# Four streams of a sequence model: one program with an order per engine in place of passes

## The chip, the core and the metric

One core of one Trainium2 chip runs the program. Its engines are TensorE (PE; PEld is its load of weights), VectorE (DVE), ScalarE (ACT), GpSimd (POOL) and SyncE (SP), which issues most DMAs; each works through its own queue in order, and engines wait for one another by semaphores. The metric is the device time in microseconds of one execution, as the median of several.

## The reference

x is 16 sequences of 256 tokens with 128 numbers each. Four layers follow one another, each an attention part and a feed-forward part on normalised tokens, added to x:

```
L0: causal attention, 8 heads, with a geometric term   then 8 experts  128-512-128, one per token, gated
L1: differential attention, 32 small heads, per token  then MLP 128-512-128, then a linear of 6-bit rounded x
L2: attention of 16 heads with low-rank additions      then 14 experts 128-256-128 (Gelu), one per token
L3: causal attention, 16 heads with wide keys          then 8 experts  128-128-128, with a capacity
```

L3's capacity counts tokens over the whole batch in order, so groups of sequences pass it in order. All is float32 where not rounded on purpose.

## The kernel before, in words

The work is cut into 8 groups of 2 sequences (4 tiles of 128 tokens). A layer is a stream with its own buffers and its own banks of PSUM (`Stream`, line 95): EARLY (E, L0, 2 banks), SECOND (S, L1, 1), MID (M, L2, 2), LATE (L, L3, 3). A group goes through E, S, M, L in turn; a stream holds one group at a time.

The program is a chain of passes (lines 1919 to 1945). In a pass each stream that is in use does its layer for one group, so that group g is in E in pass g, in S in pass g+1, in M in g+2 and in L in g+3. There are 11 passes: E; ES; ESM; five times ESML (a hardware loop, `nc.Fori`, line 1930); SML; ML; L. At the end of each pass VectorE copies x from stream to stream (line 1910), and `next_turn` (line 1912) drains all engines, clears the semaphores between two barriers, and the next pass starts at nought:

```
nc.gpsimd.dma_reset(range(group_first.num, group_last.num + 1))
nc.all_engine_barrier()
nc.sync.sem_clear(range(group_first.num, group_last.num + 1))
nc.all_engine_barrier()
```

Ahead of the passes a block of its own (lines 551 to 698) loads all weights in one list (line 557), builds constants on GpSimd (the last at line 606), folds scales into weights, multiplies wide keys and queries head by head (16 heads, lines 614 to 621 and 678 to 682), and writes tables of the experts' weights to device memory. x of the first group is loaded after it (line 807).

Inside a pass each engine's part of a stream is a Python generator that yields between steps. `take_steps` (line 700) takes the steps of the streams in a written order of letters, `ORDERS` (line 170), and all five engines use the same string of letters; steps in which an engine has nothing to do are empty. The order within each engine's queue is thereby fixed when the program is built.

The steps that matter here: every stream starts with a normalisation (line 1501 takes the statistics, GpSimd the roots at 1384, line 1513 applies them). E and L then score unit by unit (matmuls at 873 to 877, maxima on VectorE 1596 and 1597, Exp on ScalarE 1220, transposes 885, values 897). M splits its queries and keys into parts, SyncE stacks them by DMA (line 780), maxima of all units are taken (954, 1622), written as rows (791), and the units scored again with Exp (965, 1257). The three streams with experts route tokens (`choose`, `find_slots`), GpSimd scatters rows by indirect DMA to device memory (1398), SyncE loads them sorted (741), and block by block of 128 rows TensorE does the first layer (1057), ScalarE its function (1295: Relu for E and L, Gelu for M), TensorE the second (1069) and VectorE adds the bias (1740). E and L have 11 blocks, M has 17. The table of a block's expert is loaded by SyncE (`fetch_table`, lines 722 to 727) into one of three places; the load for block b+3 is issued when block b is done. Rows are stored (755), gathered by GpSimd (1405), and added to x (1748), which ends the stream's round. S works on VectorE for the most part (1779 to 1821, in turn with Exp at 1332 and sums on GpSimd) and ends at line 1892.

## Time and profile before

| | us |
|---|---|
| median of three runs | 2933.23 |
| lowest, highest | 2922.3, 2940.96 |
| profiled execution, first to last instruction (span) | 2937.0 |
| its passes: preparation and E; ES; ESM | 262, 196, 272 |
| five of ESML, 730 to 2269 | 307.7 each |
| SML; ML; L | 274, 242, 152 |

The profile lists each instruction's start and duration, and what released it if its engine was idle before. Busy times of engines overlap each other. The granted clock is the share of TensorE's full speed (1.00 is 2.4 GHz, 0.50 is 1.2 GHz; numbers between are a mix over the stretch). In the rows, early_, second_, mid_ and late_ are the buffers of E, S, M and L; early_pool, mid_pool and heads_T hold the tables of the experts of E, M and L.

### The profile page before, as it was taken

The page shows a single profiled execution, that of the slowest core. Times are in us where ns is not written, and L with a number is a line of the kernel's source. Part 1 is how long each engine was busy: PE and PEld are TensorE (multiplying, and loading weights), DVE is VectorE, ACT ScalarE, POOL GpSimd, SP SyncE. Part 2 cuts the span into 40 slices and gives each one's busy share as a digit, 9 for nine tenths or more (in the row PEclk, how much of TensorE's full clock was granted, in tenths as well). Part 3 has the DMA queues.
Part 4 walks back from the last instruction along what each step waited for, and adds up shares of the span by engine and source line. Part 5 has one row for each costly group of instructions (what it writes and reads, how often), then busy time and mean ns, then how long its engine had stood idle before and what let it go on. Part 6 is the DMA issues. An engine that isn't in the chain of part 4 may idle for free. (4 is left out here: it accounts for less than half of the span.)

```text
span 2937.0 us, 40367 instructions
## 1 busy us (share of the span) xinstructions
PE 1974.8 (67%) x12945; PEld 1381.7 (47%) x12945; DVE 1762.4 (60%) x4295; ACT 1132.8 (39%) x2730; POOL 705.2 (24%) x891
## 2 busy tenths in 40 slices
PE   4555655666978677766776678658775766657593
PEld 4233353345546544564456445645464335435452
DVE  2112856685768576857687667757685777543232
ACT  0112222332555336542554256425542353234261
POOL 1000431143014411442035203530243034100101
PEclk9757566568988788887898788879787876778695
DMA  9112031034103510352026201530153103301502
GB/s 249 24 46 74 1 110 32 1 98 136 23 29 106 150 35 2 107 158 53 2 73 183 62 2 47 173 84 16 39 153 100 22 1 100 89 9 33 142 1 60
DMA packets 183309, 207.84 MB, mean 71 GB/s; under 512 B 19792, under 2 KB 148432, under 8 KB 182640
## 3 DMA queue, kind: packets, MB, share of 16 engines
q1 hardware_dynamic: 165536, 186.19, 23.1%
q0 software_dynamic: 6144, 12.60, 1.4%
q10 hardware_dynamic: 11392, 6.18, 1.0%
q8 instruction: 114, 1.87, 0.3%
q14 instruction: 123, 1.01, 0.1%
HBM read 158.39 MB, written 42.34 MB: 68 GB/s over the span
## 5 line engine op out<-in xcount | busy, mean ns | idle before, releaser
L1450 POOL TENSOR_TENSOR second_room<-second_room 128x512 f32<-128x512 f32 x32 | 47.6, 1486 | 765.1 <-ACT second_room L1332 765.0
L1220 ACT ACTIVATE late_room<-ps,late_neg_max 128x128 f32<-128x128 f32 (+1 forms) x512 | 186.9, 420 | 69.2 <-DVE late_neg_max L1597 63.8
L1622 DVE TENSOR_REDUCE mid_room<-ps 128x2 f32<-128x512 f32 x256 | 165.1, 687 | 55.2 <-PE ps L954 52.0
L1257 ACT ACTIVATE mid_room<-ps 128x512 f32<-128x512 f32 x256 | 142.9, 598 | 132.0 <-PE ps L965 131.8
L1211 ACT ACTIVATE late_room<-ps 128x384 f32<-128x384 f32 x256 | 125.9, 492 | 155.1 <-PE ps L885 151.9
L1596 DVE TENSOR_REDUCE late_neg_max<-ps 128x1 f32<-128x128 f32 x256 | 73.5, 287 | 179.7 <-PE ps L877 179.1
L1779 DVE TENSOR_TENSOR second_room<-second_room 128x1024 f32<-128x1024 f32 x128 | 163.0, 1274 | 13.2 <-ACT second_room L1332 9.7
L1057 PE MATMUL ps<-mid_pool 128*128 128x128 f32 x544 | 107.2, 328 | 87.1 <-DMA mid_pool<-moe_tables 78.0
L875 PE MATMUL ps<-late_aT,heads_T 128*128 128x256 f32 x512 | 164.1, 405 | 0.0
L1783 DVE TENSOR_REDUCE second_room<-second_room 128x256 f32<-128x1024 f32 x128 | 156.2, 1220 | 4.4
L965 PE MATMUL ps<-mid_pool 51*128 51x256 bf16 x512 | 64.7, 338 | 130.9 <-DMA mid_pool<-max_rows 62.2
L1295 ACT ACTIVATE early_room<-ps,early_pool 128x128 f32<-128x128 f32 x352 | 100.6, 373 | 122.3 <-PE ps L1057 120.0
L1295 ACT ACTIVATE mid_room<-ps,mid_pool 128x128 f32<-128x128 f32 x272 | 84.9, 363 | 143.7 <-PE ps L1057 143.3
L885 PE MATMUL ps<-ident,late_room 128*128 128x128 f32 x768 | 135.5, 288 | 5.9 <-ACT late_room L1211 5.8
L1057 PE MATMUL ps<-early_room,early_pool 128*128 128x128 f32 x704 | 124.0, 334 | 22.0 <-DMA early_pool<-moe_tables 16.2
L1211 ACT ACTIVATE early_room<-ps 128x384 f32<-128x384 f32 x128 | 62.7, 490 | 193.6 <-PE ps L885 192.5
L1057 PEld LDWEIGHTS ps<-mid_pool 128*128 128x128 f32 x544 | 86.1, 226 | 101.8 <-DMA mid_pool<-moe_tables 89.1
L1806 DVE TENSOR_TENSOR second_room<-second_room 128x1024 f32<-128x1024 f32 x64 | 130.8, 2043 | 2.7 <-POOL second_room L1468 1.2
L1057 PEld LDWEIGHTS ps<-early_room,early_pool 128*128 128x128 f32 x704 | 115.1, 246 | 27.8 <-DMA early_pool<-moe_tables 18.5
L873 PE MATMUL ps<-causal_neg,ident_bf 128*128 128x128 bf16 x384 | 91.6, 239 | 50.2 <-ACT early_room L1220 32.1
L1596 DVE TENSOR_REDUCE early_neg_max<-ps 128x1 f32<-128x128 f32 x128 | 37.0, 289 | 142.9 <-PE ps L877 142.7
L912 PE MATMUL ps<-late_aT,wide_m 128*128 128x512 f32 x256 | 120.5, 609 | 2.6 <-DVE heads_T L1584 1.8
(389 smaller groups left out, 5174.4 us busy)
## 6 DMA issues: line engine op xcount, KB each, us to landing
early_pool<-moe_tables SPq DMA_DIRECT2D x88, 578.0 KB
mid_pool<-moe_tables SPq DMA_DIRECT2D x136, 321.0 KB
heads_T<-moe_tables SPq DMA_DIRECT2D x88, 192.5 KB
mid_pool<-mid_room SPq DMA_DIRECT2D x192, 64.0 KB
mid_room<-moe_sorted_in SPq DMA_DIRECT2D x32, 256.0 KB, 3.1
moe_sorted_out<-mid_room SPq DMA_DIRECT2D x32, 256.0 KB
early_room<-moe_sorted_in SPq DMA_DIRECT2D x16, 256.0 KB, 3.1
moe_sorted_out<-early_room SPq DMA_DIRECT2D x16, 256.0 KB, 5.8
```

The source lines that it names most:

```text
L875: pe.matmul(bank[:, P:3 * P], q[:, at0 + P:at0 + 2 * P], k[:, at0:at0 + SEQ_LEN], start=True, stop=False)
L885: mm = pe.transpose(ps[:, s.last_bank, (kt + qt) * P:(kt + qt + 1) * P], probs[s][:, n % RING, qt, kt * P:(kt + 1) * P], ident[:, :])
L912: pe.matmul(ps[:, B + b % s.banks, :], weight_of(b), aT[s][:, :], start=True, stop=True)\
L1057: mm = pe.matmul(ps[:, B + b % h_banks, c * P:(c + 1) * P], table[:, c * P:(c + 1) * P], rows_T[s][:, b, :], start=True, stop=True)
L1211: act.activation(probs_T[s][:, k % (2 * QUAD), :], ps[:, s.last_bank, 0:3 * P], ACT.Copy)\
L1220: ins = act.activation(probs[s][:, n % RING, qt, 0:w], ps[:, bank, qt * P:qt * P + w], ACT.Exp, bias=neg_max[s][:, n % RING, qt:qt + 1])
L1257: act.activation(probs_T[s][:, n % (2 * QUAD), :], ps[:, B + slots.index(("unit", n)) % s.score_banks(at), :], ACT.Exp)\
L1295: ins = act.activation(hidden[s][:, b % RING, c * P:(c + 1) * P], ps[:, B + b % h_banks, c * P:(c + 1) * P], m.func, bias=tables[s][:, b % ...
L1622: dve.tensor_reduce(all_max[:, :, (h % 2 * 8 + h // 2) * GROUP_SEQS + seq], ps[:, B + n % s.banks, :].rearrange("p (q k) -> p q k", q=2), ...
L1779: link(dve.tensor_tensor(prod.rearrange("p (i j d) -> p i j d", i=n, j=DIFF_Q), q[:, i * n:(i + 1) * n, :].unsqueeze(2).broadcast_to(shape ...
L1783: tick(dve.tensor_reduce(dscores[:, i * 256:(i + 1) * 256], prod.rearrange("p (n d) -> p n d", d=DIFF_D), AX.X, ALU.add))
L1806: tell(dve.tensor_tensor(dprod[:, :, :, :], v.unsqueeze(1).broadcast_to(shape), dw[:, 0, half * n:(half + 1) * n].unsqueeze(2).broadcast_t ...
```

## The change

There is one block. Each engine has one string of letters over the whole program, of its own, and empty steps are gone. A letter takes the next step of that stream on that engine; a stream's generators for groups 0 to 7 follow one another, and P is the preparation, which is now cut into steps of its own. Nothing is cleared: semaphores count on through all groups, and a wait for the n-th signal of group g is for g times the signals per group plus n.

```
+        def nth(told, g, n):
+            return told, g * a_round[told.name] + n
...
+def take_steps(engine, programs):
+    running = {letter: itertools.chain.from_iterable(rounds) for letter, rounds in programs.items()}
+    for letter in ORDERS[engine]:
+        next(running[letter])
...
+        def steps_of(prepare, early, second, mid, late):
+            rounds = {"P": [prepare()]}
+            for s, program in ((EARLY, early), (SECOND, second), (MID, mid), (LATE, late)):
+                rounds[s.letter] = [program(g) for g in range(GROUPS)]
+            return rounds
```

x lies in a ring of five places through which a group's x stays where it is; the copies from stream to stream and L's buffer for the result are gone. SyncE loads x and the weights in the order of their use:

```
+                def load_x(g):
+                    if g >= 1:
+                        sp.wait_ge(*nth(x_here, g - 1, 16))
+                    if g >= X_RING:
+                        sp.wait_ge(*nth(x_sent, g - X_RING, 16))
+                    sp.dma_start(x_of(g), x_v[:, g * TILES:(g + 1) * TILES, :]).then_inc(x_here, 16)
+                def prepare():
+                    load_x(0)
+                    for dst, src in early_loads:
+                        sp.dma_start(dst, src).then_inc(early_here, 16)
+                    for dst, src in m0_loads:
+                        sp.dma_start(dst, src).then_inc(m0_here, 16)
+                    yield
+                    for dst, src in second_loads:
+                        sp.dma_start(dst, src).then_inc(second_here, 16)
+                    yield
...
+                def experts(s, m, g):
+                    if g == 0:
+                        sp.wait_ge(*tables_here[m])
+                    sp.wait_ge(*nth(sig("tables_known"), g, 1))
...
-        def next_turn():
-            nc.gpsimd.dma_reset(range(group_first.num, group_last.num + 1))
-            nc.all_engine_barrier()
-            nc.sync.sem_clear(range(group_first.num, group_last.num + 1))
-            nc.all_engine_barrier()
...
-        with nc.Fori(0, GROUPS - 3) as g:
-            with nc.Block(no_gpsimd_drain=True) as block:
-                group_block(block, list(STREAMS), x_v[:, bass.ds(g * TILES + 3 * TILES, TILES), :],
-                            out_v[:, bass.ds(g * TILES, TILES), :])
-            next_turn()
```

Early in TensorE's string stand preparation's products for the experts of L0 and S's rounded weight; the low-rank products of M and the 16 of L follow E's first 49 steps. The four streams' step functions are the same but for finer steps (a unit's scores, its transposes and its values are steps of their own), and octets of the attention's output are turned back one by one, not in waves. GpSimd no longer waits at the end of a round for its own scatter and gather. The old weights of steps, from which a common order came, are gone.

The strings of VectorE and ScalarE, in full (PE has 2467 letters, POOL 217, SP 468):

```
"DVE":
        "PEPEEPEEPPEPPEEEEEEEEEEEEEEEEEEEEEEEPPPPPPPPPPPPPPPPPEEEEEEEEEEEEESESESEESESESESSESESSESESSESSSSSESS"
        "SSSSSSSSESSSSSESSSEEESSESSEEESEESESESEESSSSMMEMMEMEMMMMMMEMMEMMMMMMEMMMMEMMMMEMMMMEMMMMEMMEMMESESESS"
        "SESEESESESSESSESSESSESMMSMMSSMMSSMSMESMMESSESESSESSSSSSESMSEMMESSMESMSMEMSMSMSESMEMMEEMEMSMESEMSMESM"
        "MLMLEMMEMELLLLLLLLLMMLLMMEMMLMMELMMLMMELMMLMMEMMEMMLLMMEMMLMMEMMLEMMMMLLMMLLELLSELLSELSSSSLLESSEESLS"
        "ELSSLELSLESSESLLSESMMLMLMESLLMMESSSMLLELMLMMLLESESLESSLESLEMSMSESMSSSMESMSSMSEMMSSMEELSMLSMLEEMLSMLE"
        "MSLESMLEMLESMLSSSMLSMLEMEMMMELLELLLLLLMMLMMLMMEMMEMMLLMMLMMLEMMLMMLEMMLMMLEMMLMMMMLLMMELMMLEMMLLLLLL"
        "ELESLESLSESESLELSESLSELSESLESSLSLESSELSEMMLMMSLESMMLESMLLESSMESMMLLLLESESLLESLESSLESSMSSSMLMEEMSSMEE"
        "SMSEMSMELEMLESSMLSSMMLSLSMSMSLLMMSMLSSMLESMLELMMMEMELLLLLLLMMLMMMMELMMEMMLMMMMELMMEMMLMMLMMELMMLMMEL"
        "MMELMMLMMLMMLLELLSELSLLESSLSESEESLSELSLESLSESSELSLESSLELSESLSLSSSMMLMMLESLEMMLSMLLESMSMMLLSSLLLLSSLL"
        "ESSLSELSMSESMLMESMEMMESSMSSMEMELLEEMSMELSMLEMSLEMESLMLSSSMLMSLELELMMEMEMMMEELLLLLLLLMMLMMMMELMMEMMLM"
        "MLMMELMMEMMLLMMELMMLMMLLMMMMLLMMLEMMLEMMLLESLLSLSLSLLSESLLSEESESLLESESSLESSLELSSLESSELSLMMEMMSSLSMML"
        "ESMLLESMESMMLLLLESESLLESSLESSSLESMLMSMSSEMESMEEMSSEMSMLELSMEMLELSMSSSMLMLSMLSSMLEMEMSLLLEEMMEMELLMML"
        "MEELLLLLLLLMMLMMEMMLMMELMMLEMMLLMMLMMLMMLMMLEMMLLMMEMMLLMMEMMLLMMSMMLELSELELSSLESLSLLSSLELSESLSSLESS"
        "LELSSLELSESLLSESSSESMMEMMLLESMMLLEMSESLLMLMMLESLESSESSSSEESSEESMEMLSLMEMELESMLSMSSMMSLLSSSMMLLMMSMMS"
        "LSMLEMLSMEEELEEMMLMLEMMMLLELELLLLLLLMMLMMEMMLEMMLMMLLMMLMMLMMLMMLEMMLSMMLLMMLSMMLMMSMMLLMMSMMLLSSLLS"
        "LSLSSLLSSLLSSLSLSLSLSSLLSSSSLLLLSSMMLMMLSMMLSMLSMLMMSSSSSSSSSLLLSSLSMLSMLMLSMLSMLSMSLLMMMSMLMSSMMSMM"
        "MMMMLMLMMMLLLLLLLLLLLMMLMMLLMMLMMLMMLMMLLMMLMMLMMLMMLLMMMMLLMMLMMLMMLMMLLMMLLLLLLLLLLLLLLLLLLLLMMMMM"
        "MMMMMLLLLLLLLMLMLLMMMMLMMMMMMMMMMMMLLLLLLLLLLLLLLLLLLLLLLLLLLLLLLLLLLLLLLLLLLLLLLLLLLLLLLLLLLLLLLLLL"
"ACT":
        "EEEPPEEEEEEEEEEEEEEEEEEEEEEEEEEEEEEEEEEEEEEEEEEEEEEEEEEEEEEESESSEEEEESESEEEEEEEEESESEESEEESEEEEEEEEE"
        "EEEEEEESESESSSSEESEEEMEMMEEEEEEEEMMMMMMMMMSMMSMSMMEMMEMMMEMMMMMEMMSSEMMMEMMEMMMEEMMMEMEMSMEESEMMMEEE"
        "ESEEEEEMEMEMMEMMSEMEMEMEEMEEMEMEEMESMMEEMSSMSESMSMMEMEMSEEEEEMEMMLLELLLLLLLLELELLLLLLELLELLLELLELLLL"
        "ELLLLLLLLLLLLLLMMLLMMLLMMLLLMSMMSELMMSLEMMMEMMLMMMLLMMLSMSLMMMMLLMEMMLLMMLLEMLLMMEEMMLLLSEEMLMMLESML"
        "LELELLLLEMELLLLELEMEEEMLEEEEELSEMEMLEMMEMMMEMEMEMEEMESMELEEMELLMLEMLLEMMLMLMLSMELMELSMSLSLSSLEEESEEE"
        "MMMEELLLLLLLLELEELLELLLLLLELLLLLELLLLLLLLLLLLLLLLLLMMLLMMLLMMLLMLLLMMEMMSLELMSMMSEMMMMMLLMMLLMEMMLLM"
        "MSEMSLLLMMEEMMLLMEEMMLLMMEMLELMMLESEMLLEEELLSMEELLELLELELLMLELMEELEEELEEEESMEEMLEMMMEMEMELMEEMMEMMSM"
        "LEMLLLLLEMMLMMLLSEEMMSLSLSESMSMELLEELSMEMMELLLLLLLEELLEELELELLLLLLLLLLLLLLLLLLLLMMLLMMLSMMLSLMLESMME"
        "MMEMLLLMMMMLMLMMSEMMSLLMEMMLLMEEMLLMLMEMLELMMLLMEESMMLELEMMLSLLMEEMMLELMELLLLLLEMLEELLELLLLMELLSELML"
        "LLLLLMMEEMMMELMEMELEMESMEMEEMEMEEEMELMELMLLLELMMSLLEMMELSMSLSSMSLMLLEESEEELEEEMMMEELLLLLLLLEELELELLL"
        "LLLLLLLLLLLLLLLLLLLLLLLLELLLMMESMMLSLMMSLMLMMLLMMLLLMMMLLEMMMLLSMMESMMLLEMLLMMEELMMMEEMMLLMMELELMLSM"
        "MELMMESLLMLEMMLELMEEELLMELLLLELELLMLELELMESEEELEEEEMMEMMEMLEMELMEMEMEESMMEMLLMMELLLLEMMLLMSSSMSLSMSL"
        "MELEMLEEMLEESLEEEEMMEMELLLLLLLLLELELLLLLLLLLLLLLLLLLLLLLLLLLLELLLEELLLLLSLLMMSMMSLLMMLMLELMMLLMMLLML"
        "LLMMLSEMMSLLLMEEMMLLMEMMLELMMLEMMLLEMLLSMMELLEMMSLLLMEEMMLELMMLMEEMMLMEELEEMEEEEELSEEMEMLLEEEEEMEEME"
        "EMMLLMEMSMLLLMELMEMLLMMMMLSLEEMSMSLSLESMSMMEMLELEMMSEEEEEMLEMLMLLLELLLLLLELLLLLLLLLLLLLLLLLLLLLLLLLL"
        "LSSLLSLLLLLLLLLLMMLMMLLMMLLSMSLLMMLLMMLMLLMMLLMMLLLMMMLLMMSLLMLLMMSLMMLLMMMLMMLLMLMMLMMMMMMLSMLMLMLS"
        "LLLLMLMMMLLMMLMLMMLMLSMLMSLSMSMSSMMMMMSMMMMLMLMLLLLLLLLLLLLLLLLLLLLLLLLLLLLLLLLLLLLLLLLLLLLLLLLLLLLL"
        "LLLLLLLLMMLLMMLLMMMLLMMLLMMLLMLLLMMLMMLLMLMMLMMMMMLMMMMMMMLMMMLMMMMMMMLMLLLLMLLLMMLLMMLLMMLMLMMMMMMM"
        "MMMMMMMMLLLLLLLLLLLLLLLLLLLLLLLLLLLLLLLLLLLLLLLLLLLLLLLLLLLLLLLLLLLLLLLLLLLLLLLLLLLLLLLLLLLLLLLLLLLL"
        "LLLLLL"
```

Counted from VectorE's string (letters from 0 to 1799; a round has 41 steps of E, 49 of S, 67 of M, 65 of L, 222 in all), the first and last letter of each stream's rounds:

```
group      0         1         2         3         4          5          6          7
E       1-64    65-193   195-376   380-600   602-814   818-1033  1037-1244  1251-1465
S     66-142   194-298   379-519   603-741   817-960  1043-1184  1265-1407  1469-1597
M    143-299   300-517   520-738   742-966  967-1190  1191-1415  1416-1602  1603-1734
L    301-529   530-752   753-976  977-1195 1196-1412  1417-1591  1604-1722  1735-1799
```

## Rows read from the trace of the kernel before

**Rows 1.** The page: span; busy us (share of the span) xinstructions of each engine
```profile
span 2937.0 us, 40367 instructions
PE 1974.8 (67%) x12945; PEld 1381.7 (47%) x12945; DVE 1762.4 (60%) x4295; ACT 1132.8 (39%) x2730; POOL 705.2 (24%) x891
```

**Rows 2.** Windows: stretch, us, busy us (xinstructions) per engine, PEclk, DMA share, GB/s
```profile
0.00:81.00 81.00, 30.03 (x137) 29.41 (x137) 15.52 (x71) 1.49 (x2) 7.86 (x59) 1.00 0.95 244
81.00:262.00 181.00, 96.76 (x461) 66.33 (x461) 29.53 (x112) 36.95 (x105) 11.33 (x13) 0.65 0.16 49
458.00:730.00 272.00, 173.97 (x1032) 115.21 (x1032) 178.00 (x371) 87.42 (x209) 78.69 (x92) 0.68 0.25 70
730.00:1038.00 308.00, 228.31 (x1601) 163.27 (x1601) 216.44 (x528) 142.46 (x342) 85.80 (x104) 0.82 0.27 76
2269.00:2543.00 274.00, 177.23 (x1140) 118.03 (x1140) 190.61 (x416) 104.40 (x235) 77.03 (x91) 0.74 0.21 53
2543.00:2785.00 242.00, 160.50 (x1060) 107.40 (x1060) 91.04 (x287) 90.23 (x217) 20.65 (x24) 0.75 0.24 60
2785.00:2937.00 152.00, 90.79 (x569) 62.63 (x569) 45.19 (x157) 52.56 (x131) 10.36 (x12) 0.74 0.11 30
```

**Rows 3.** Line 1914: duration ns min/median/max, first and last start us
```profile
L1914 POOLq DRAIN  x10: 256/256/321, 262.0 to 2785.5; - x10
```

**Rows 4.** M's first and last line, in pass ML, then ESML
```profile
L1501 DVE BATCH_NORM_STATS2 mid_stats<-mid_x x8: 275/276/295, 2544.2 to 2684.9; 128x6 f32<-128x128 f32 x8
...
L1748 DVE SCALAR_TENSOR_TENSOR mid_x<-mid_zz,mid_gate,mid_x x4: 344/344/350, 2783.4 to 2784.2; 128x128 f32<-128x128 f32 x4
...
L1501 DVE BATCH_NORM_STATS2 mid_stats<-mid_x x8: 276/278/295, 732.0 to 899.0; 128x6 f32<-128x128 f32 x8
...
L1748 DVE SCALAR_TENSOR_TENSOR mid_x<-mid_zz,mid_gate,mid_x x4: 347/347/352, 1033.9 to 1034.7; 128x128 f32<-128x128 f32 x4
```

**Rows 5.** E's first and last line, first pass; the last constant
```profile
L1501 DVE BATCH_NORM_STATS2 early_stats<-early_x x8: 274/276/295, 86.5 to 179.9; 128x6 f32<-128x128 f32 x8
...
L1748 DVE SCALAR_TENSOR_TENSOR early_x<-early_zz,early_gate,early_x x4: 346/346/352, 259.9 to 260.7; 128x128 f32<-128x128 f32 x4
...
L606 POOL TENSOR_SCALAR_AFFINE_SELECT before<-before x1: 429/429/429, 8.1 to 8.1; 128x196 f32<-128x196 f32 x1
```

**Rows 6.** S's first and last line in pass ES
```profile
L1501 DVE BATCH_NORM_STATS2 second_stats<-second_x x8: 275/276/294, 268.7 to 440.4; 128x6 f32<-128x128 f32 x8
...
L1892 DVE TENSOR_TENSOR second_x<-ps,second_x x1: 692/692/692, 455.7 to 455.7; 128x512 f32<-128x512 f32 x1
```

**Rows 7.** Waits, 730 to 2269: who <- what: us in all, times, longest
```profile
DVE mid_stats L1501 <- issue: 20.9, 4, 5.6
...
PE ps L1057 <- DMA mid_pool<-moe_tables: 51.9, 20, 5.4
```

**Rows 8.** Windows inside the first full pass, columns as in rows 2
```profile
750.00:810.00 60.00, 56.20 (x388) 34.11 (x387) 45.20 (x99) 34.88 (x86) 0.00 (x0) 1.00 0.13 24
810.00:830.00 20.00, 11.17 (x103) 6.75 (x103) 8.87 (x23) 6.83 (x18) 0.00 (x0) 0.78 0.02 3
830.00:970.00 140.00, 105.72 (x850) 80.31 (x848) 111.89 (x255) 78.52 (x187) 54.83 (x66) 0.82 0.32 97
970.00:1038.00 68.00, 41.90 (x223) 34.31 (x223) 33.60 (x88) 16.52 (x43) 25.07 (x29) 0.71 0.43 115
```

**Rows 9.** Groups of ScalarE: busy us, mean ns, idle us before them
```profile
L1295 ACT ACT_TABLE_LOAD x20 | 25.7, 1283 | 0.4
```

**Rows 10.** The chain that ended last: start us, us, what
```profile
2903.89 3.44 DMA heads_T<-moe_tables
...
2914.67 2.45 DMA heads_T<-moe_tables
```

More of the change, by code:

```diff
@@ L21 @@
 GROUPS = SEQS // GROUP_SEQS
+X_RING = 5
 BANK = 512
@@ L206, in sequence_model @@
+def take_steps(engine, programs):
+    running = {letter: itertools.chain.from_iterable(rounds) for letter, rounds in programs.items()}
+    for letter in ORDERS[engine]:
+        next(running[letter])
+    for letter, program in running.items():
+        assert next(program, "over") == "over", f"{engine}: {letter} has more steps than the order"
 def sequence_model(nc, a, out):
@@ L700, in take_steps @@
-        def take_steps(streams, programs):
-            letters = "".join(s.name[0].upper() for s in streams)
-            order = ORDERS[letters] if len(streams) > 1 else letters * len(WEIGHTS[streams[0]])
-            for letter in order:
-                next(programs[letters.index(letter)])
-            for program in programs:
-                assert next(program, None) is None, "a program has more steps than weights"
-        def steps(n):
-            for _ in range(n):
-                yield
@@ L1335, in second @@
-                    yield from steps(2)
-                    keep_turn(s, "diff_out", aT[s][:, :])
+                            yield
+                        act.wait_ge(*nth(dscores_ready, g, t + 1))
+                        if t >= 1:
+                            act.wait_ge(*nth(dprobs_used, g, t))
+                        act.activation(dprobs.rearrange("p i j -> p (i j)"), dscores, ACT.Exp).then_inc(dexp_ready, 1)
+                        yield
+                    keep_turn(s, g, "diff_out", aT[s][:, :])
@@ L1362, in late @@
                                                 lambda b: wide_c[:, b:b + 1])
-                    yield from experts(s, MOE3, "moe3_router")
-                programs = {EARLY: early, SECOND: second, MID: mid, LATE: late}
-                take_steps(streams, [programs[s]() for s in streams])
+                    yield from experts(s, MOE3, g, "moe3_router")
+                take_steps("ACT", steps_of(prepare, early, second, mid, late))
             @block.gpsimd
```

1419 lines of the change are left out of this document (664 added, 755 removed).

## The prediction

> **What bounds the kernel now.** I read the page's busy lines first [rows 1]: no engine is full over the 2937.0 us span; TensorE has 67%, VectorE 60%. An average over passes with different limits says little, so the table by pass comes next [rows 2]; its borders are the ten places where the queues are drained and reset [rows 3]. The reader is to see there that no pass is bound by one engine: the first full pass (all four streams, 308 us) has TensorE busy 228.3 and VectorE 216.4 us, and the last three (274, 242, 152 us) have ever less. What fills a pass is a stream's own chain of waits. In the pass of M and L alone, M runs from 2544.2 to 2784.6, 240 us, though VectorE has 91 us of work in it; in the full pass it runs from 732.0 to 1035.1, 303 us, 63 us more, only because others share the engines [rows 4]. So the time is M's chain eight times, each time stretched, with E and S once ahead and L once behind: 262 + 196 + (272 + 5 full passes + 274 + 242) + 152. The bracket, from the border at 458 to that at 2785.5, is 2327 us; its five full passes (730 to 2269) are 307.7 each.
>
> The new orders keep this skeleton. In VectorE's string M's eight rounds stand end to end, and L's last round follows M's last (the table of letters). M's rounds 1 to 5 hold 216 to 225 letters, about a whole group's 222; round 0 holds 157 = E + S + M, round 7 holds 132 = M + L. So the new time is again a start, eight rounds of M, and L, and I price these three. The profiled execution's span stands 3.8 us above the median of the three runs (2933.2, between 2922.3 and 2941.0), and no other time of that execution is on record; I sum in the span and give the sum as the forecast of the median. About 1% is what a measurement of this kernel can tell from no change.
>
> **The start.** Now E's first normalisation runs at 86.5, when all weights were loaded and folded, and E's last step ends at 261.1: 174.6 us [rows 5]. In the new order x is the first load; E's first step on VectorE waits for it alone, the next for five small loads and the constants, whose last builder ends at 8.6. Two further pieces of preparation (folding the first experts' weights, S's weights) stand among E's first steps on VectorE and wait for loads. Bounds for E's first step: 9 us, and 60 if its loads have to share with the rest (DMA is at a share of 0.95 over the first 81 us [rows 2]). I take 16, nearer to the first, since they are issued ahead of the rest. The sixteen products for L stand behind E's routing, where E waits for its own DMAs; without that cover they cost at most VectorE's 15.5 us of the first 81. E(0) ends at 16 + 174.6 = 191.
>
> Now S runs beside E from 268.7 to 456.4, 188 us [rows 6], both in one common order. In the new one S(0) has 28 of E's steps between its 49. Bounds: 188, and 100 (what VectorE has more in the SML pass than in the ML pass, 190.6 - 91.0 [rows 2]: S's own work). 178, near the first, because S's products, sums on GpSimd and values follow one another. M(0) starts at 191 + 178 = 369.
>
> **A round of M.** Gone at each border are the drains, two barriers, the clearing of semaphores, and in the loop a wait of VectorE for nothing but its instructions, 5.2 us each (20.9 in 4 times [rows 7]); with two drains of 0.26 [rows 3] some 6 us. The three copies of x on VectorE go too; at 3 of 528 instructions I count them as nothing. This alone makes a full round 307.7 - 6 = 302, the upper bound. The lower is M with only L beside it, 240.
>
> What the lock-step costs decides between them. Behind the pass's first 20 us the engines work at a high rate from 750 to 970, but for a hole from 810 to 830 (TensorE 11.2 of 20, VectorE 8.9); in the last 68 us VectorE has 33.6 and TensorE 41.9, as the tails of three streams' experts come together [rows 8]. Without passes the streams stand shifted: E(4) begins 140 letters, of 222, ahead of M(3), so M's tail lies beside another group's attention. At the rate of the two good stretches VectorE has (45.2 + 111.9) of 200, 0.785, and its 216.4 us take 276; TensorE has (56.2 + 105.7) of 200, 0.81. Its granted clock was 0.82 over the pass and 0.87 in these stretches, both a mix of the two levels (1.00 is 2.4 GHz, 0.50 is 1.2); were all its work in step with the clock, 228 would become 214; I take half of that, 221, which gives 273. So 275 for a full round, 0.894 of 307.7. Rounds 0 and 6, nearly full, get the same share: 272 becomes 243, 274 becomes 245. The ML round is M's chain already: 242 becomes 238. Sum: 243 + 5 x 275 + 245 + 238 = 2101.
>
> **What the shift adds.** Exp and Gelu need different tables on ScalarE. In lock-step the Exps and Gelus of the streams lie apart: 20 loads stand at the line of the experts' first layer, and each needs one back, 40 in all. Walking through ACT's new string with the streams' steps I count 74, up to 16 in a round of M. A load takes 1283 ns, with 0.4 us of idle ahead of all 20 [rows 9]. All 34 more on the path cost 34 x 1.3 = 44 us; hidden in ScalarE's idle time (142 of 308 us busy), 0. I take half, 22, as half of the new ones (17, 37 against 20) are M's own Gelus.
>
> The Trainium skill ("ScalarE: Activation LUTs", What ACT_TABLE_LOAD costs) speaks more strongly against such a shift: each switch is a load of some 1.28 us and a drain of 1.38. The trace agrees on the load and shows no drain; by the page the 34 would cost up to 90 us, an estimate from it.
>
> **The rest.** Waits added: the load of x for round 5 waits until round 0's result is sent, with all later loads of SyncE's queue behind it; L(0) ends at letter 529 of VectorE's 1800 and E(5) begins at 818, so it is there in time and costs nothing. The first experts' tables are waited for in round 0 alone: all loads and tables were done within 81 us before, and E needs them some 130 us after its start. Otherwise every stream issues the same instructions; GpSimd (86 of 308 us busy) and SyncE get orders of their own, and what a bad one costs is rival D. The end stays: L(7) alone, 151.
>
> **Sum.** 369 + 2101 + 22 + 151 = 2643 us.
>
> **Rivals.**
> A, the forecast: 2643, with 2580 to 2700 as its own range. Chance 0.50.
> B, the orders pack better: M's steps go first and its rounds come near the bare chain. For it: VectorE and TensorE need only 216 and 228 us. Against it: 228 of 248 is 0.92, more than any long stretch of now shows. 356 (191 + 165), 235 + 5 x 248 + 240 + 235, 151: 2457. Chance 0.22.
> C, it doesn't do what it says: borders and the late start go, but the rounds stay stretched, as the short rings of buffers between engines hold them, not the lock-step. For it: beside L alone M takes 240 us with VectorE at 91 and ScalarE at 90 us busy in that pass, so waits are most of its chain. Against it: the hole and the tails named above. 383 (195 + 188), 2327 - 8 x 6, 151: 2813. Chance 0.15.
> D, slower, by SyncE's queue: loads of tables and rows, and stores, wait there in one written order, and a load for M's next block may stand behind another stream's wait. M holds three tables, so a late one stops TensorE's queue at the block and all that is behind it. Now TensorE waits for one 20 times in five passes, up to 5.4 us [rows 7]; a load that nothing hides takes 2.5 to 3.4 us [rows 10]. At 3 us for each of 8 x 17 blocks: 2643 + 408 = 3051; from 290 / 136 = 2.1 us a block on it is slower than now. Against it: the same queue served the same loads in one order before. Chance 0.11.
> E, a switch of tables holds ScalarE twice as long as its load, and all 34 lie on the path: 34 x 2.6 = 88 in place of 22, 2709. Against it: the idle time of 0.4 us. Chance 0.02. The page named above has such a rule.
>
> **Chances and range.** Faster by over 1%: A, B, E and 0.12 of C, 0.86. Within 1%: 0.03 of C and 0.02 of D, 0.05. Slower: the other 0.09 of D. The range leaves out D and the far ends of B and C, 2 in 10: 2450 to 2830.
>
> **What would show it.** Right: no drains inside the span; E's first normalisation before 30 us and M's first step before 390; M's rounds end to end at 260 to 290 us where all four streams run; TensorE and VectorE over 0.70 and 0.65 of the span, without a notch every 300 us; some 75 table loads. Wrong: M's rounds at 300 (C) or under 255 (B); TensorE waiting for moe_tables by hundreds of us (D); E starting after 60 us, which would mean that the loads and not the order of the preparation held it.

## The result, and the profile after

The changed kernel takes 2803.7 us (median of 4 runs, 2796.9 to 2809.9) beside 2937.1 (4 runs, 2922.3 to 2944.1) for the kernel before in the same job: a ratio of 0.9549, 95% interval 0.9515 to 0.9582. It is faster, by 4.5% where the forecast was 9.9%; 2804 lies in the forecast's range, near its upper end. The profiled execution has a span of 2797.4 us, 154 more than the 2643 forecast. The page, beside [rows 1]:

```profile
span 2797.4 us, 39811 instructions
PE 1981.5 (71%) x12945; PEld 1398.2 (50%) x12945; DVE 1751.1 (63%) x4271; ACT 1162.7 (42%) x2764; POOL 708.7 (25%) x891
```

The engines do the same work as before in less time. Where the 154 us lie, the windows show, cut at M's first normalisation in each group (columns as in [rows 2]): S(0), then M(0), M(1), M(3), M(5), M(6), M(7) and L(7) alone. M's rounds stand end to end, as forecast.

```profile
241.00:419.40 178.40, 93.50 (x373) 57.46 (x373) 124.12 (x216) 36.18 (x77) 64.08 (x76) 0.55 0.05 16
419.40:694.20 274.80, 173.78 (x1034) 117.44 (x1032) 175.83 (x369) 101.30 (x220) 78.70 (x92) 0.68 0.28 69
694.20:968.60 274.40, 223.16 (x1606) 160.41 (x1607) 213.35 (x520) 150.62 (x354) 84.41 (x100) 0.87 0.29 83
...
1264.10:1555.60 291.50, 231.06 (x1626) 165.43 (x1624) 216.16 (x528) 153.39 (x356) 85.97 (x104) 0.85 0.30 84
...
1849.80:2144.80 295.00, 236.72 (x1636) 173.14 (x1635) 217.08 (x531) 141.45 (x350) 87.97 (x106) 0.82 0.31 84
2144.80:2416.40 271.60, 180.92 (x1207) 128.05 (x1205) 190.98 (x425) 104.34 (x249) 80.61 (x95) 0.78 0.26 63
2416.40:2649.00 232.60, 159.00 (x1060) 109.98 (x1060) 90.17 (x286) 90.26 (x217) 20.68 (x24) 0.76 0.25 63
2649.00:2797.40 148.40, 88.68 (x569) 61.44 (x569) 45.13 (x158) 52.67 (x131) 10.38 (x12) 0.76 0.11 30
```

The reader is to hold these against the terms of the sum. S(0) takes 178 us, M(7) 233 for 238, L(7) 148 for 151. But M(0) starts at 419, not 369, and of M's full rounds only M(1) takes the forecast's 275 us (274); M(2) to M(5) take 292 to 296. M(0) and M(6) take 275 and 272, not 243 and 245. So two things are to be explained: 50 us in the start, and 107 in the rounds, once the 22 us that the forecast had for table loads are set against them. By the forecast's own signs, M's first step before 390, full rounds of 260 to 290 us and VectorE over 0.65 of the span (it has 0.63) are not met.

The start first. These windows are of E(0); the second view is ScalarE's timeline from 33 us on (start us, us, what, and in brackets the idle time before it and what ended that; ACTq is its queue).

```profile
20.00:40.00 20.00, 14.27 (x71) 12.15 (x70) 9.72 (x36) 0.20 (x1) 0.00 (x0) 0.65 0.96 277
40.00:80.00 40.00, 0.00 (x0) 0.00 (x0) 0.00 (x0) 0.00 (x0) 0.00 (x0) 0.50 0.98 199
80.00:241.00 161.00, 98.76 (x507) 72.96 (x507) 31.60 (x133) 35.26 (x102) 10.06 (x11) 0.63 0.25 62
```

```profile
34.25 0.20 ACT L1106 ACTIVATE lam_exp<-lam_sum 128x2 f32<-128x2 f32 x1 [14.99 <-DVE lam_sum L1471]
34.32 0.65 ACTq L1112 DMA_DIRECT2D moe_tables<-in_m_w_dram  x1
34.99 5.45 ACTq L1112 DMA_DIRECT2D moe_tables<-in_m_b_dram  x1
40.47 16.76 ACTq L1112 DMA_DIRECT2D moe_tables<-in_m_w_dram  x1
57.27 11.51 ACTq L1112 DMA_DIRECT2D moe_tables<-in_m_b_dram  x1
...
83.59 0.73 ACT L1162 ACTIVATE early_room<-ps,geo_neg_max 128x128 f32<-128x128 f32 x2 [49.13 <-issue]
```

For 40 us no engine computes. ScalarE's queue holds eight copies of the later experts' tables (a step of the preparation) between E's first steps, and they keep the queue for 49 us, 0.7 to 16.8 us each. E's first Exp stands behind them, and the view names no other engine that it waited for. In the same 40 us the DMA engines are at a share of 0.98, so the view alone does not say whether the queue or the transfers hold E. The first experiment does.

In the rest the profile bears the forecast out: a DRAIN only in the first 0.4 us and at each engine's end; E's first normalisation at 3.8 us; 75 table loads; TensorE's wait for M's tables is 54 us in the whole span, beside 52 in five passes before [rows 7] (who <- what: us, times, longest):

```profile
PE ps L1001 <- DMA mid_pool<-moe_tables: 54.4, 32, 7.4
```

### The profile page after: what moved, and what is told of

It reads as the page before. It is cut to its first block and busy times, and to the rows that moved or that the text cites. A ratio compares the mean times of both kernels' runs of the same rounds, so it can differ in the third digit from the quotient of the medians.

```text
span 2797.4 us, 39811 instructions
## 1 busy us (share of the span) xinstructions
PE 1981.5 (71%) x12945; PEld 1398.2 (50%) x12945; DVE 1751.1 (63%) x4271; ACT 1162.7 (42%) x2764; POOL 708.7 (25%) x891
## 5 line engine op out<-in xcount | busy, mean ns | idle before, releaser
L1162 ACT ACTIVATE late_room<-ps,wide_neg_max 128x128 f32<-128x128 f32 (+1 forms) x512 | 189.4, 429 | 78.4 <-DVE wide_neg_max L1597 76.1
L1001 PE MATMUL ps<-mid_pool 128*128 128x128 f32 x544 | 124.2, 368 | 85.4 <-DMA mid_pool<-moe_tables 54.4
L825 PE MATMUL ps<-wide_aT,heads_T 128*128 128x256 f32 x512 | 156.6, 388 | 0.0
L1001 PEld LDWEIGHTS ps<-mid_pool 128*128 128x128 f32 x544 | 100.9, 259 | 109.7 <-DMA mid_pool<-moe_tables 71.2
L823 PEld LDWEIGHTS ps<-causal_neg,ident_bf 128*128 128x128 bf16 x384 | 38.6, 101 | 232.1 <-ACT early_room L1162 155.4
L1162 ACT ACTIVATE early_room<-ps,geo_neg_max 128x128 f32<-128x128 f32 (+1 forms) x256 | 93.9, 422 | 115.7 <-DVE geo_neg_max L1597 66.3
L1354 POOL DMA_INDIRECT geo_zz<-moe_sorted_out,geo_slot_no x32 | 31.7, 990 | 428.4 <-DMA moe_sorted_out<-early_room 421.1
L1001 PE MATMUL ps<-early_room,early_pool 128*128 128x128 f32 x704 | 113.5, 312 | 36.7 <-DMA early_pool<-moe_tables 27.0
L861 PE MATMUL ps<-wide_aT,wide_m 128*128 128x512 f32 x256 | 128.1, 649 | 4.3 <-ACT wide_aT L1119 3.5
L1001 PEld LDWEIGHTS ps<-early_room,early_pool 128*128 128x128 f32 x704 | 100.7, 219 | 56.0 <-DMA early_pool<-moe_tables 32.5
```

The source lines that it names most:

```text
L825: pe.matmul(bank[:, P:3 * P], q[:, at0 + P:at0 + 2 * P], k[:, at0:at0 + SEQ_LEN], start=True, stop=False)
L861: pe.matmul(ps[:, B + b % s.banks, :], weight_of(b), aT[s][:, :], start=True, stop=True)\
L1001: mm = pe.matmul(ps[:, B + b % h_banks, c * P:(c + 1) * P], table[:, c * P:(c + 1) * P], rows_T[s][:, b, :], start=True, stop=True)
L1162: ins = act.activation(probs[s][:, n % RING, qt, 0:w], ps[:, bank, qt * P:qt * P + w], ACT.Exp, bias=neg_max[s][:, n % RING, qt:qt + 1])
```

## The experiments

M's rounds are read below as the time from M's first normalisation in a group to the next one's. Where only the strings change, the diff shows one row of VectorE's; all five are new.

**1. The copies on another queue.**

```diff
@ ScalarE, prepare
-                    for dst, src in m2_copies + m3_copies:
...
@ SyncE, prepare, behind the last loads
+                    for dst, src in m2_copies + m3_copies:
+                        with nc.allow_non_contiguous_dma(reason="columns of tables, once"):
+                            sp.dma_start(dst, src).then_inc(later_built, 16)
```

> The eight copies of the later experts' tables are issued by SyncE, behind its last loads, instead of by ScalarE in front of E's Exps. Theory 1 (ScalarE's queue stood still for them): E(0) has no hole of 49 us, ends at 190 to 197 instead of 240, everything behind it moves with it, and the time falls by 40 to 50 us against the changed kernel, to about 2755. Theory 2 (the hole is the DMA engines' load of these copies and of the weights, whichever queue issues them): E(0) still ends at 230 to 240 and the time stays within 10 us of the changed kernel's 2804.

Measured: 2761.6 us (4 runs, 2758.1 to 2773.2), ratio 0.939, interval 0.9366 to 0.9414: 42 us less. The same stretch, S's first step, and two of SyncE's issues:

```profile
40.00:80.00 40.00, 27.78 (x102) 15.62 (x102) 6.23 (x20) 10.51 (x29) 0.00 (x0) 0.50 0.95 199
```

```profile
L1503 DVE BATCH_NORM_STATS2 diff_stats<-xs x4: 277/278/295, 199.9 to 200.5; 128x6 f32<-128x128 f32 x4
```

```profile
52.39 7.45 SPq L652 DMA_DIRECT2D moe_tables<-in_m_w_dram  x1
59.88 8.24 SPq L652 DMA_DIRECT2D moe_tables<-in_m_b_dram  x1
```

S starts at 199.9 instead of 241. The DMA engines move 199 GB/s in both stretches, and on SyncE the eight issues still take 36 us together (0.6 to 8.2 each), but no computation waits behind them. It was the queue, as theory 1 had it. The Trainium skill ("DMA: Bandwidth & Descriptors", Issuing engines are not separate DMA queues) says that spreading issues over engines saves only the sequencer's time to start them, usually small beside the transfer. The trace agrees that the transfers were no faster, with 199 GB/s in both; but that time was not small here, 49 us of a compute engine's queue, and to have it back was the gain.

**2. The old orders in the new program.** Each stream's steps on each engine stand where the old common order had their instructions, pass behind pass.

```diff
 VectorE, one row
-        "MSLESMLEMLESMLSSSMLSMLEMEMMMELLELLLLLLMMLMMLMMEMMEMMLLMMLMMLEMMLMMLEMMLMMLEMMLMMMMLLMMELMMLEMMLLLLLL"
+        "SMLSMLMESLMSLMLSSLLLMELSLMLSMMSLMSMLMESELMSMMELLEELELESLLESLEMMLLEMMLMMELLMMESMMLMMELMMLELMMELMMLEMM"
```

> The changed program with the orders of the kernel before: one common order of the four streams, pass behind pass, split by engine; preparation and E(0) as in the changed kernel, no barriers. It takes the orders alone out. Theory 1 (the orders gain something by themselves, though less than forecast): full rounds of 297 to 303 us (307.7 less 5 to 10 for the borders), 40 table loads, time 2845 to 2880, 40 to 75 us above the changed kernel. Theory 2, rival C of the prediction (borders and the late start are the whole gain, the orders bring nothing): 2795 to 2815.

Measured: 2902.5 us (4 runs), ratio 0.988, interval 0.9844 to 0.9916; 99 us slower than the changed kernel, and above what either theory gave. Its first and last full round, without any barrier:

```profile
697.60:1006.70 309.10, 228.22 (x1601) 162.84 (x1601) 216.94 (x526) 142.92 (x342) 84.28 (x104) 0.84 0.28 75
...
1931.30:2238.60 307.30, 226.79 (x1601) 160.16 (x1601) 217.37 (x526) 142.71 (x342) 84.80 (x104) 0.85 0.28 76
```

The five full rounds take 308.2 us on average, the passes with barriers took 307.7. So the borders cost nothing that their absence gives back in a full pass: the drains and clearings went, and other waits filled the place. M's full rounds, from the first normalisation to the last addition, take 305 to 310 us there; in the first full pass of before it was 303 [rows 4]. The 35 us that this kernel gains lie ahead of them (M's first normalisation is at 431, before at 463.5) and in the last rounds. The orders are therefore worth more than the forecast's rival C gave them: all but 35 of the 133 us. Both kernels have the copies in ScalarE's queue, so the gain apart from the orders may be larger without them; that was not run.

**3. No change of tables on ScalarE.**

```diff
-MOE2 = Experts("moe2", 14, 2, ACT.Gelu)
+MOE2 = Experts("moe2", 14, 2, ACT.Relu)
```

> M's experts use Relu in place of Gelu, so that part of the result is another; ScalarE then never has to change its table between Exp and Gelu. Theory 1 (the 74 loads are on the path as the forecast took them, half hidden): the time falls by 30 to 50 us. Theory 2 (ScalarE, 0.50 busy in the full rounds, hides them): under 12 us. Theory 3 (they are what stretches M's rounds from 275 to 294): 8 x 19 = 100 us or more.

Measured: 2800.9 us (4 runs), ratio 0.9527, interval 0.9502 to 0.9551, which overlaps the changed kernel's. ScalarE has 96 us less to do, 74 of 75 table loads of 1283 ns, and the time moves by no more than the noise, as theory 2 had it. The largest group of loads in the changed kernel, and the page of this run:

```profile
L1224 ACT ACT_TABLE_LOAD x37 | 47.5, 1283 | 0.7
```

```profile
PE 1981.4 (71%) x12945; PEld 1398.5 (50%) x12945; DVE 1753.7 (63%) x4271; ACT 1066.8 (38%) x2690; POOL 707.0 (25%) x891
```

**4 and 5. More work for TensorE, and as much for VectorE.**

```diff
                         pe.matmul(bank[:, 0:P], ident_bf[:, :], causal_neg[:, :], start=True, stop=False)
+                        pe.matmul(bank[:, 0:P], ident_bf[:, :], causal_neg[:, :], start=False, stop=False)
...
-                        tick(dve.tensor_reduce(dmax[:, :, 0], rows, AX.X, ALU.max))
+                        link(dve.tensor_reduce(dmax[:, :, 0], rows, AX.X, ALU.max))
+                        tick(dve.tensor_reduce(dmax[:, :, 0], rows, AX.X, ALU.max))
```

> Each of the 96 products that add the causal mask in a group (128 columns each) is issued twice, to the same result: more work for TensorE alone, 11 to 21 us a group by the 219 to 229 ns of one and half of that where two overlap. Theory 1 (TensorE sets the full round, at 0.81 of its time): full rounds grow by what TensorE's busy time grows, divided by 0.81, so by 13 to 26 us, and the time by 80 to 160 us. Theory 2 (VectorE or the chain of M's waits sets it): rounds grow by under 5 us, the time by under 40.

> In the changed kernel S's row maximum (a reduction on VectorE, 1219 ns, four in a group) is taken twice, to the same result: 4.9 us a group and 39 us in all more for VectorE, as much as the doubled masks gave TensorE (41 us). Theory 1 (VectorE's queue, with S's long steps between the short ones of the others, sets the full round): rounds grow by 5 us or more, the time by 35 to 50 us. Theory 2 (neither engine's amount of work sets it, so VectorE gives what TensorE gave): the time grows by 15 to 25 us. Theory 3 (M's own chain sets it): under 10 us.

Measured: masks twice 2824.0 us (4 runs), ratio 0.9607, 0.9575 to 0.9639, 20 us more; maximum twice 2847.4 (4 runs), ratio 0.9684, 0.9655 to 0.9712, 44 us more. By the pages TensorE's busy time rose by 41 us in the one, VectorE's by 40 in the other:

```profile
PE 2022.7 (72%) x13713; PEld 1445.8 (51%) x13713; DVE 1757.8 (62%) x4271; ACT 1162.6 (41%) x2764; POOL 706.0 (25%) x891
```

```profile
PE 2001.3 (70%) x12945; PEld 1408.6 (49%) x12945; DVE 1790.8 (63%) x4303; ACT 1163.3 (41%) x2764; POOL 707.2 (25%) x891
```

A microsecond more on VectorE costs 1.1, on TensorE 0.5, though TensorE is the busier of the two. That is not how a kernel bound by TensorE's amount of work behaves, and it fits theory 2 of the first and theory 1 of the second. VectorE's addition lies in S, so it says that S's time on VectorE is paid in full, by whatever way. Part of the 44 us may be the clock: TensorE, which has no more to do there, is busy for 20 us longer, at 0.765 over the span instead of 0.773.

**6 to 9. New strings, nothing else.** All four have the first experiment's copies, and a plan made from the durations of the steps in the traces of the changed kernel and of experiment 2: each engine takes, of the streams' next steps that are ready, the one with the longest remaining chain plus an offset for its stream. In the first (replanned) a search set the offsets for each engine, and S is held back, M and L are put forward.

```diff
 VectorE, one row: changed kernel, replanned, strict
-        "MSLESMLEMLESMLSSSMLSMLEMEMMMELLELLLLLLMMLMMLMMEMMEMMLLMMLMMLEMMLMMLEMMLMMLEMMLMMMMLLMMELMMLEMMLLLLLL"
+        "LEMEMEMSMSMSMLEMLSSEMMSLEMLMELSMESMLSMLSMLESLSESMMLELSMESSESMMMLLESLESSESLLESLSMMLLMMELMMSSSMMLLMMLM"
+        "LLLLLEELLLEEMMLMMLEMMEMMEMMMMLMMLMMLMMEMMSMMEMMSMMSMMSMMSMMSMSSESSSSSSSSSSSESSSMSEESESSESMMMEMSESMME"
```

> The program with the copies on SyncE and with new strings of letters, nothing else: planned from the durations of the steps in the traces of the changed kernel and of the lock-step one, S's steps held back by some 100 us of remaining chain, M's and L's put forward by 50 and 90. Theory 1 (the written order is what holds M's rounds at 294; engines and chain allow less): M's full rounds of 255 to 280 us; an estimate from those durations laid end to end in the new order is 2571, and as the same estimate was 13 us under the chip for the first experiment and 41 under for the lock-step, the time is 2590 to 2660. Theory 2 (sharing the engines costs 294 us a round in any order): rounds of 285 to 300, 2740 to 2780.

> As the replanned kernel, planned from the same durations, but strictly by the longest remaining chain, no stream held back. Theory 1 (the rule is what loses: it puts S's long VectorE steps in front of M's and L's short ones): rounds of 290 to 310 us and 2800 to 2860 us, an estimate from the same durations being 2837. Theory 2 (the rule is right, and the durations it was applied with were off): as fast as the replanned one within 30 us.

> As the strict one, but S is held back by 110 us of remaining chain, M and L put forward by 50 and 90, the same on every engine. Theory 1 (S's place is most of it): an estimate from the same durations is 2698, so 2700 to 2745. Theory 2 (only the fine search over single engines gains): 2790 or more.

> Planned as the replanned kernel, from the same durations and with the same places for all streams on all engines, but on VectorE S is not held back: there its steps stand by their remaining chain alone. Theory 1 (S's place on VectorE is what costs: its steps of 1.2 to 2.5 us stand in front of M's and L's short ones, and M waits): most of what separates the strict order (2926) from the replanned one (2631) comes back: an estimate from the durations is 2946, and 2850 to 3030 holds it. Theory 2 (the gain is spread over all engines' strings): under 2750.

Measured: replanned 2630.9 us (4 runs, 2624.0 to 2637.8), ratio 0.8967, interval 0.8943 to 0.899; strict 2925.5 (8 runs), 0.9967, 0.9946 to 0.9988; S later, one offset for all engines, 2775.0 (4 runs), 0.9463, 0.943 to 0.9497; S not held back on VectorE 3020.9 (4 runs), 1.0261, 1.0235 to 1.0288. The same instructions take 2631 or 3021 us, by the strings alone. Two of the four came as expected, the replanned kernel and the last; the strict order is 65 us above the end of its range, and S later 30 us above, between its two theories.

The replanned kernel is 131 us below experiment 1. Its rounds M(1), M(3) and M(7):

```profile
648.30:918.80 270.50, 221.26 (x1618) 153.18 (x1617) 222.25 (x531) 146.28 (x350) 85.95 (x105) 0.93 0.31 83
...
1190.00:1460.60 270.60, 221.45 (x1605) 154.13 (x1603) 212.35 (x528) 138.81 (x341) 88.39 (x105) 0.90 0.33 88
...
2247.10:2472.50 225.40, 161.20 (x1060) 109.86 (x1060) 89.02 (x279) 90.45 (x217) 19.43 (x22) 0.75 0.26 65
```

The same 1200 us of both, the changed kernel ahead of the replanned one:

```profile
700.00:1900.00 1200.00, 968.88 (x6718) 688.18 (x6721) 889.54 (x2163) 617.48 (x1459) 350.96 (x419) 0.85 0.31 84
```

```profile
700.00:1900.00 1200.00, 970.07 (x7244) 669.52 (x7244) 961.36 (x2351) 628.29 (x1535) 395.95 (x469) 0.91 0.30 80
```

TensorE is busy as long in both and does 7244 products instead of 6718: a product takes 970.07 / 7244 = 134 ns instead of 144, at a granted clock of 0.91 instead of 0.85. Part of that is another mix of products in the stretch: over the whole program the same 12945 products take 1923.4 us instead of 1981.5, 149 ns instead of 153. VectorE goes from a share of 0.74 to 0.80.

```profile
PE 1923.4 (73%) x12945; PEld 1327.9 (51%) x12945; DVE 1736.6 (66%) x4271; ACT 1114.0 (42%) x2722; POOL 705.6 (27%) x891
```

Where in M's round the time went, the additions behind M's 17 expert blocks show, in M(3) of the changed kernel and of the replanned one. Below them are the windows of these blocks, of the changed kernel and then of the replanned one: M(3), what M's own products take of it (TensorE's busy time and products, PEclk, DMA share, GB/s), and M(5):

```profile
L1733 DVE TENSOR_TENSOR mid_room<-ps,mid_pool x17: 257/286/292, 1457.6 to 1542.1; 128x128 f32<-128x128 f32 x17
```

```profile
L1730 DVE TENSOR_TENSOR mid_room<-ps,mid_pool x17: 257/291/293, 1384.2 to 1446.2; 128x128 f32<-128x128 f32 x17
```

```profile
1451.70:1542.40 90.70, 66.78 (x401) 53.83 (x400) 58.49 (x167) 50.46 (x96) 28.11 (x36) 0.71 0.46 129
1451.70:1542.40 90.70, 26.72 (x136) 0.71 0.46 129
2042.10:2125.60 83.50, 57.38 (x334) 50.03 (x334) 50.16 (x126) 31.97 (x77) 24.03 (x32) 0.73 0.47 131
```

```profile
1380.40:1446.50 66.10, 50.76 (x325) 39.16 (x325) 41.19 (x130) 30.08 (x70) 12.52 (x15) 0.94 0.53 147
1380.40:1446.50 66.10, 21.43 (x136) 0.94 0.53 147
1914.40:1976.60 62.20, 45.48 (x332) 38.93 (x333) 17.85 (x75) 29.32 (x79) 10.27 (x12) 0.95 0.74 215
```

85 us from the first block to the last become 62, as much as the whole rounds differ by (292 and 271). In both windows M has the same 136 products; in the changed kernel 265 products of the other streams stand among them instead of 189, and M's own take 27 us of TensorE instead of 21, at a clock of 0.71 instead of 0.94. The number of the others' products alone does not set it: in M(5) they are 198 and 196, and the windows 84 and 62 us. What does, their kind, the clock or VectorE's share, was not separated.

The last of the four was to show that S's long steps stand in front of M's. The number came as expected (2946 estimated, 2850 to 3030 given), the mechanism did not. M's rounds themselves are 244 to 273 us there, shorter than in the changed kernel. But M stands still between them. M(5)'s last additions, S's last step for group 6, and M(6)'s first step, in that run:

```profile
L1737 DVE SCALAR_TENSOR_TENSOR xs<-lora_zz,lora_gate,xs x4: 344/344/350, 2217.0 to 2217.8; 128x128 f32<-128x128 f32 x4
...
L1503 DVE BATCH_NORM_STATS2 lora_stats<-xs x4: 279/280/296, 2300.4 to 2301.0; 128x6 f32<-128x128 f32 x4
...
L1860 DVE TENSOR_TENSOR xs<-ps,xs x1: 692/692/692, 2299.7 to 2299.7; 128x512 f32<-128x512 f32 x1
```

M waits 82 us for S(6), S started late since E(6) ended late, and E(1) to E(6) take 279 to 359 us (196 to 306 in the replanned kernel). S(0) is done in 162 us there instead of 188, while E(1) beside it takes 279 instead of 196. So in that order it is E that is held up beside S, and M that is starved of groups; that E loses its place on VectorE is how the plan was made, and no view was read for it.

S later, which holds S back on every engine, starves M too, but because S itself is late: S(6) starts at 1779 and takes 362 us. M(5)'s last additions, M(6)'s first step and S(6)'s last:

```profile
L1737 DVE SCALAR_TENSOR_TENSOR xs<-lora_zz,lora_gate,xs x4: 347/347/352, 2038.8 to 2039.6; 128x128 f32<-128x128 f32 x4
...
L1503 DVE BATCH_NORM_STATS2 lora_stats<-xs x4: 276/277/295, 2141.6 to 2142.2; 128x6 f32<-128x128 f32 x4
...
L1860 DVE TENSOR_TENSOR xs<-ps,xs x1: 691/691/691, 2140.9 to 2140.9; 128x512 f32<-128x512 f32 x1
```

So an order's price has two parts, and the traces give both. From M's first normalisation to its last addition, the eight rounds take 2223 us in the changed kernel, 2087 in the replanned one, 2407 in the strict one, 2094 with S later and 2048 with S not held back on VectorE. Between them M stands for 6, 6, 0, 149 and 471 us. The strict order stretches M; the last two starve it; the replanned one does neither.

**10 and 11. The additions of 4 and 5 in the replanned kernel** (the same two diffs).

> The replanned kernel with each causal-mask product issued twice: some 41 us more of TensorE's time, which cost the changed kernel 20. Theory 1 (with the better order TensorE is nearer to being the bound, at 970 of 1200 us in the full rounds): 30 to 60 us more than 2631. Theory 2 (both engines keep slack, the order only shortened waits): 10 to 25 us more.

> The replanned kernel with S's row maximum taken twice: 39 us more for VectorE, which cost the changed kernel 44. Theory 1 (held back, S has slack, and VectorE no longer stands in M's way): under 20 us more than 2631. Theory 2 (VectorE's amount of work sets the round in any order, at 961 of 1200 us): 35 to 50 us more.

Measured: masks twice 2658.6 us (4 runs), ratio 0.9043, 0.9028 to 0.9058, 28 us more; maximum twice 2664.5 (4 runs), ratio 0.9065, 0.9049 to 0.9082, 34 us more. Neither theory of the two holds as it was put: TensorE's addition now costs 0.5 to 0.7 of itself (55 us more busy by the pages), VectorE's 0.8 (42 more). So work added on either engine is paid for by half or more, and S has no free slack even held back.

**12. The heads of the queues.** By my reckoning from the changed kernel's trace, which no view gives, VectorE stood 194 of the 1451 us of the full rounds at a step that was not ready while another stream's next step was.

```diff
 VectorE, one row
-        "MSLESMLEMLESMLSSSMLSMLEMEMMMELLELLLLLLMMLMMLMMEMMEMMLLMMLMMLEMMLMMLEMMLMMLEMMLMMMMLLMMELMMLEMMLLLLLL"
+        "MLSEMLSEMLELMMLSLMSSELLESMLMEMMMELLLLLLLELLLLLLMMMMEMMEMMLLMMEMMEMMLMMMMLLMMELMMLEMMMMLMMLLMMLMMELMM"
```

> The kernel with the copies on SyncE, its own order kept as a rank: by the durations of the steps in the traces, each engine takes the foremost step that is ready, where the written order would let it wait at a step that is not. Steps move by 2 to 3 places on average (TensorE 2.3, VectorE 3.0), none by more than 28, and no stream is put forward or back. Theory 1 (the loss is at the heads of the queues: an engine stands at one stream's step that is not ready, with another stream's step ready behind it; in the changed kernel's full rounds VectorE stands so for 194 of 1451 us, TensorE for 77): most of the way from 2762 to 2631 is gained, an estimate from the durations being 82 us less, so 2670 to 2710. Theory 2 (the rank of the streams is what loses, S before M above all): under 20 us gained, 2742 or more.

Measured: 2756.0 us (4 runs), ratio 0.9369, 0.9334 to 0.9404, 6 us below experiment 1, whose interval it overlaps. My theory 1 fell. In the trace M(1) and M(2) are done in 273 and 271 us (273 and 293 in experiment 1), but M then stands for 15 and 19 us (3 and 3), so what is passed at one head is in part paid elsewhere. Moving steps by a few places does next to nothing; moving the streams against each other does.

**13 and 14. Which stream.** The one takes experiment 12 and sets S back on VectorE alone, by 40 us (the other engines' strings follow from the new plan). The other is planned as the replanned kernel, with S's offsets and no others.

```diff
 VectorE, one row: 13, 14
+        "EMSMELSEMELSMMLLSMSLLESELESMEMLMMMLLELLLLELLLLLELMMMMELMMMMLEMMLMMMMLMMLEMMLMMLEMMMMLMMLLMMLMMEMMLLM"
+        "MMLMLSLESMSMSLMSLLSELSLLESSSMESMLLLEMSLMSSMELLSESESMMLESSSMLELMMMESESSESSESSESSSMMLSMMLEMMLEMMSMMLEM"
```

> As the re-timed kernel (2756), but on VectorE S stands 40 us further back than in the changed kernel's own order; all else keeps its rank. Theory 1 (S's place on VectorE is what the changed order loses by): 2640 to 2700. Theory 2 (S's place matters only where it is extreme, as in the strict order, and the replanned order gains by the streams' places together): 2720 to 2760.

> Planned as the replanned kernel, with S held back as there, but E, M and L at their remaining chain, not put forward. Theory 1 (holding S back is nearly all): under 2700. Theory 2 (M and L, which end last, have to stand in front too): an estimate from the durations is 2743, and the estimates of the planned orders were 60 to 89 under the chip, so 2790 to 2840; that is still 85 to 135 under the strict order's 2926.

Measured: 2735.5 us (4 runs), ratio 0.9286, 0.9249 to 0.9323, 21 us below experiment 12; and 2779.8 (4 runs), ratio 0.9436, 0.9387 to 0.9484, 10 us under the range of its theory 2. S's place in the changed order, moved by 40 us, is worth some 20 us, not the 130; a larger move was not tried alone. And of the four plans strict, S held back, M and L forward without holding S back on VectorE, and both together, the times are 2926, 2780, 3021 and 2631: the one without the other gives 146 or takes 95, both together give 295. These four are not a clean table of two by two, as the third holds S back on the other engines. In experiment 14 E's rounds are short (194 to 231 us for the first four) but M(0) to M(3) take 274 to 314, and M never stands between them: by the plan E and S, which feed, are then in front of M and L, which end last.

## Why the prediction was right and wrong

**The start, wrong by 50 us, 43 of them shown by experiment 1.** The step that failed is "E(0) ends at 16 + 174.6 = 191". I counted what stands among E's first steps on VectorE, and said that further pieces "wait for loads" there. I did not look at ScalarE's queue, in which the eight copies now stand ahead of E's Exps. The trace of before had them on the same queue, from 27 to 69 us, when ScalarE had nothing else to do until 91.58:

```profile
27.32 0.65 ACTq L644 DMA_DIRECT2D moe_tables<-in_m_w_dram  x1
...
64.99 4.03 ACTq L644 DMA_DIRECT2D moe_tables<-in_m_b_dram  x1
91.58 0.60 ACT L1169 ACTIVATE early_aT<-ps 128x512 f32<-128x512 f32 x1 [64.06 <-PE ps L817]
```

With them on SyncE E(0) ends at 198 and M(0) starts at 376.5 instead of 419. In the replanned kernel E(0) ends at 191, the forecast's number, but by luck: it starts at 3.8, not 16, and takes 187 us, not 174.6. S(0) is 178, as forecast.

**A round of M, wrong by 107 us in the sum.** M(1) to M(5) take 76 us more than 5 x 275, M(0) and M(6) 58 more than forecast, M(7) 5 less, and the 22 for table loads came to nothing. The steps of it:

"Gone at each border ... some 6 us": experiment 2 has no borders and rounds of 308.2. In full passes nothing came back. What fills the place was not tried.

"At the rate of the two good stretches ... 275": in M(2) to M(5) VectorE's share came out as 217 / 295 = 0.74, not 0.785; TensorE's as 0.80, near the 0.81, but of 231 to 240 us of busy time instead of the 221 that I had taken from its clock (the granted clock was 0.82 to 0.85 in these rounds, 0.82 before). In M(1) it holds: 213 / 274 = 0.78, and 223 us of TensorE at a clock of 0.87. The failing step is the sentence in front of it: that without passes the shifted streams would hold a good stretch's rate in every round, because M's tail lies beside another group's attention. It lies beside the end of E's attention and S, but beside L's experts too (in M(3) 32 products of E's values and 36 of L's blocks), and only in M(1) is it shorter than in lock-step. From M's first block to its last it takes 64 us in M(1), 75 to 85 in M(2) to M(5), and 80 in the first full pass of before (76 to 77 in the next four):

```profile
L1740 DVE TENSOR_TENSOR mid_room<-ps,mid_pool x17: 228/282/292, 942.3 to 1021.9; 128x128 f32<-128x128 f32 x17
```

The engines can do what I computed. In the replanned kernel M(1) to M(4) have 213 to 221 us of TensorE, at shares of 0.81 for TensorE and 0.785 for VectorE, and take 269 to 271. Its time, 2631, is 12 us from the 2643 I gave, and that is luck in part: its start, M(0) and M(6) are 11, 25 and 11 us longer than forecast, M(1) to M(5) 33 us shorter in all, M(7) 13, and the 22 for table loads are not there. So what I priced was a good order, not the written one. Nothing that I found in the profile of before says how good a new order is. Whether it could have been read from the letters is not shown; I had counted them only by the round (M's rounds 1 to 5 hold 218 to 225, not 216 to 225, which changes nothing), and a count of the others' products among M's last does not tell it (experiment 6).

Rounds M(0) and M(6), 243 and 245 by the same share, took 275 and 272, as long as before (272 and 274). A share taken from the full round was wrong for them even in the replanned kernel (268 and 256); I think that with less than a full set of streams they are nearer to M's chain. M(7) and L(7) are right within 6 us.

**Table loads, +22, not seen in the time.** There are 75 loads, where I had counted 74; experiment 3 takes 74 out and gains 3 us, within the noise. ScalarE, at half its time in the full rounds, hides them. The Trainium skill ("ScalarE: Activation LUTs", What ACT_TABLE_LOAD costs) prices a switch at a load and a drain of 1.38 us; the load is 1283 ns in this trace too, but no drain stands beside a load (0.7 us of idle ahead of 37 of them, experiment 3), and even the load costs next to nothing here. Rival E falls with it.

**The rivals.** C (2813) came nearest to the number, and its mechanism is wrong: borders and start gave 35 us, the orders 99, and with the same rings of buffers the replanned kernel's rounds are 270. D, a late table: TensorE's wait for M's tables stayed at 54 us in all. B: rounds of 248 came in no good order; 257 to 271 in the replanned one, and where M(1) and M(2) took 244 and 246, with S not held back on VectorE, M stood for 64 and 84 us behind them.

**Taken together**: 2643 + 50 (the start, 43 of it ScalarE's queue) + 107 (M's rounds, the 22 for table loads included) - 3 (L) = 2797.

## What to carry to other kernels

When a prologue is turned into a stream, list every queue that its DMA issues move to, and what stands behind them: an issue held a compute engine's queue for up to 17 us here while the DMA engines were full. In a program whose engines run written orders, price the order and not only the work: the same instructions took 2631 to 3021 us here. Longest remaining chain first was not enough in this one; what helped was to let the streams that end last pass those that feed them, and to hold back a stream of long steps, but not so far that the next stream waits for it. To judge an order, read two sums from its trace: how long the rounds of the stream that sets the pace take (M here), and how long it stands between them.
